# Centring one group on ScalarE alone, and bunching the reads of the routed results

**Profile.** One profiled execution on the slowest core, in us unless ns is written; L12 is line 12 of the kernel. 1 busy time (PEld: TensorE's weight loads), 2 busy tenths in 40 slices (PEclk: granted clock), 3 DMA queues, 4 the chain that ended last, 5 costly groups with the idle time before them and its releaser, 6 DMA issues.

```text
span 935.1 us, 19123 instructions
## 1 busy us (share of the span) xinstructions
PE 885.2 (95%) x5846; PEld 789.8 (84%) x5847; DVE 694.1 (74%) x2382; ACT 550.0 (59%) x1588; POOL 435.0 (47%) x569
## 2 busy tenths in 40 slices
PE   7789999889999899999999999999999998889998
PEld 3478999678778799899999998999989986779996
DVE  7876776688897776675787767878587765767786
ACT  4445555346555666765666766667468663555553
POOL 0672788560400554342333343555358781136672
PEclk9989999999999999999999999999999999889999
DMA  9232545460100010000000004993001134024475
GB/s 350 93 132 74 150 152 177 108 152 12 57 1 1 23 35 2 1 1 2 1 1 1 2 1 121 320 305 84 1 13 41 38 113 151 24 63 126 134 238 178
DMA packets 52451, 81.32 MB, mean 87 GB/s; under 512 B 5824, under 2 KB 37184, under 8 KB 52352
## 3 DMA queue, kind: packets, MB, share of 16 engines
q1 hardware_dynamic: 44672, 58.26, 20.6%
q0 software_dynamic: 7680, 21.83, 7.5%
HBM read 40.01 MB, written 40.06 MB: 86 GB/s over the span
## 4 chain that ended last, share of the span: by engine, by line
PE 73%; DVE 14%; ACT 6%; issue 4%; POOL 1%; DMA 1%; DVEq 0%; POOLq 0%; ACTq 0%
PE ps L782 36%; PE ps L787 30%; PE ps L1028 4%; DVE RR L1261 3%; ACT RR L1071 2%; PE ps L937 2%; PE ps L910 1%; DVE PA L1636 1%; DVE st L1302 1%; DVE FA L1261 1%; DVE PA L1261 1%; PE ps L825 1%; POOL yr L1765 1%; DVE RA L1261 1%; ACT RA L1071 1%
## 5 line engine op out<-in xcount | busy, mean ns | idle before, releaser
L1796 POOL TENSOR_SCALAR SP<-SP,RC 128x128 f32<-128x128 f32 (+1 forms) x256 | 192.3, 768 | 246.4 <-DVE RC L1685 246.2
L1261 DVE TENSOR_TENSOR RR<-ps,RR 128x256 fp32r<-128x256 f32 (+2 forms) x322 | 157.7, 525 | 71.0 <-ACT RR L1071 70.4
L787 PE MATMUL ps<-RR,RA 128*128 (+1 forms) x1002 | 177.3, 317 | 4.6 <-DVE RA L1261 4.3
L1071 ACT ACTIVATE RR<-ps 128x256 fp32r<-128x256 f32 (+2 forms) x322 | 137.1, 469 | 28.3 <-PE ps L782 26.0
L1230 ACT ACTIVATE SP<-SP,NB 128x128 f32<-128x128 f32 (+1 forms) x256 | 113.5, 445 | 67.4 <-DVE NB L1675 67.1
L787 PEld LDWEIGHTS ps<-RR,RA 128*128 128x128 f32 x1002 | 144.4, 190 | 8.9 <-issue 6.0
L782 PE MATMUL ps<-xh,RR 128*128 128x512 f32 x368 | 132.5, 404 | 0.0
L1636 DVE SCALAR_TENSOR_TENSOR PA<-R,IW,PA 128x128 f32<-128x128 f32 x240 | 94.3, 454 | 40.9 <-ACT R L1222 40.8
L1765 POOL DMA_INDIRECT yr<-FA,IDX x78 | 84.0, 1077 | 53.0 <-ACT FA L1071 20.2
L787 PE MATMUL ps<-RR 128*128 128x256 f32 x768 | 103.2, 284 | 2.3 <-DVE RR L1261 2.2
L787 PEld LDWEIGHTS ps<-RR 128*128 128x128 f32 x768 | 96.3, 190 | 3.4 <-DVE RR L1261 3.0
(11 more groups left out here) (236 smaller groups left out, 1921.5 us busy)
## 6 DMA issues: line engine op xcount, KB each, us to landing
xg<-stage SPq DMA_DIRECT2D x15, 1161.0 KB, 15.0
FA<-xg SPq DMA_DIRECT2D x78, 129.0 KB, 2.1
RAW<-wex_in SPq DMA_DIRECT2D x16, 352.0 KB, 7.1
RAW<-wex_in SPq DMA_DIRECT2D x16, 256.0 KB, 7.0
X<-yr POOLq DMA_DIRECT2D x6, 512.0 KB, 5.5
RAW<-yr SPq DMA_DIRECT2D x6, 512.0 KB, 5.4
RAW<-wsh_in SPq DMA_DIRECT2D x6, 384.0 KB, 7.6
X<-x_in SPq DMA_DIRECT2D x4, 512.0 KB, 5.0
```

The source lines that it names most:

```text
L787: return e.matmul(o, a, c, start=start, stop=stop, skip_group_check=True)
L1071: return e.activation(o, i, ACT.Copy)
L1261: return e.tensor_tensor(o, p, q, alu)
L1796: ins = e.tensor_scalar(SP[:, k, i, o:o + w], SP[:, k, i, o:o + w], RC[:, k, 2 * i + z:2 * i + z + 1], None, ALU.mult)
```

**Starting point.**

- time, median of 3 runs: 937.06 us (934.03 to 937.07)
- profiled execution, its own time: 937.07 us
- its span: 935.1 us
- TensorE matmul busy: 885.2 us (95%)
- VectorE busy: 694.1 us (74%)
- ScalarE busy: 550.0 us (59%)
- GpSimd busy: 435.0 us (47%)
- chain that ended last: PE 73%, DVE 14%, ACT 6%, issue 4%
- DMA over the span: 81.32 MB, mean 87 GB/s

**Reference program.**

```python
x = x + 0.5 * _L0_ffn_ref(_layernorm(x, axis=-1), ...)
x = x + _L0_attn_ref(_layernorm(x, axis=-1), ...)
x = x + 0.5 * _L0_ffn_ref(_layernorm(x, axis=-1), ...)

def _layernorm(x, axis=-1, eps=1e-05):
    m = jnp.mean(x, axis=axis, keepdims=True)
    v = jnp.var(x, axis=axis, keepdims=True)
    return (x - m) / jnp.sqrt(v + eps)

# the block, cut to its core: 8 experts, the best 2 per token, and a shared one
scores = jax.nn.softmax(x @ gate_w, axis=-1)
topk_w, topk_idx = jax.lax.top_k(scores, K)
comb = comb.at[jnp.arange(T)[:, None], topk_idx].add(topk_w)
g = jax.nn.silu(jnp.einsum('td,edh->teh', x, w_gate)) * jnp.einsum('td,edh->teh', x, w_up)
routed = jnp.einsum('teh,ehd,te->td', g, w_down, comb)
shared = jax.nn.silu(x @ sw_gate) * (x @ sw_up) @ sw_down
```

**Change tried.** Two lines of the list. The four rows of group 0 that "centre" normalizes ahead of the attention were shared between VectorE and ScalarE, two each; now ScalarE takes all four. And in the second routed part the reads of groups 0, 1 and 2 stood at steps 25, 26, 28, 29, 35 and 36 of the tile loop; now the four of groups 0 and 1 stand at step 25 and the two of group 2 at step 35.

```diff
-    yield from [(p, "a", 0, 4, 0) for p in ("stats", "rough", "moments")] + centre("a", 0, 0, "dve", "act") + [("gain", 0, 1, 0)]
+    yield from [(p, "a", 0, 4, 0) for p in ("stats", "rough", "moments")] + centre("a", 0, 0, "act") + [("gain", 0, 1, 0)]
...
     def fill5(j):
-        if j in (25, 26, 28, 29, 35, 36):
-            yield ("read", 1, *divmod((25, 26, 28, 29, 35, 36).index(j), 2))
+        if j in (25, 35):
+            yield from [("read", 1, g, r) for g in ((0, 1) if j == 25 else (2,)) for r in range(2)]
         elif j == 39:
             yield ("store", 0, 0)
```

**Forecast.** It took the turn to the shared block as bound by waits through VectorE and ScalarE (+1.2 us), and the reads as hidden behind busy TensorE (0): 937.06 + 1.2 = 938.3 us; predicted 938.2 us, between 934.8 and 941.0 us.

**Outcome.** New time over old: 1.0062, so slower.

| | before | after |
|---|---|---|
| time, median of 12 runs | 936.07 us (931.79 to 940.79) | 941.72 us (938.69 to 943.82) |
| ratio | | 1.0062, 95% interval 1.0046 to 1.0078 |
| profiled execution, its own time | 937.07 us | 940.23 us |
| its span | 935.1 us | 938.2 us |

The account below looks back on a forecast made before the run.

Parts of the forecast that it names:

- The centring: Turn from first routed stage to shared block: two more ScalarE activations start the transposes and all behind 1.1 to 1.2 us later.
- That hides the burst: End of second routed stage: the fetch behind the four bunched reads lands before its tile is needed, so 0 us.
- The landing: Fetch behind the bunched reads: 2 MB at 326 GB/s is 6.4 us, so it lands near 898 us.
- The slack: Tile loop of the second routed stage: the tile fetched behind the burst is needed near 900 us or later.
- Six tiles ahead: Tile loop of the second routed stage: a tile is fetched six tiles before use, at about 2.0 us each.
- The strongest way to the other side: Burst delays fetches and GpSimd's scatters, two or three tiles starve TensorE 2 us each: about 943 us; 6% slower by over 0.5%.

**Why the prediction was wrong.**

It said 938.2 us (934.8 to 941.0; its sum, 937.06 + 1.2, gives 938.3), with 6% for a loss over 0.5%. Measured were 941.72 us, 0.62% over before.

**Main cause.** The change bunches four reads of 512 KB right ahead of the fetch of a tile of 129 KB. With 2 MB in flight that fetch took 9.1 us instead of 4.5 us at most, its tile was due 4.7 us after the issue, and TensorE stood still for 4.3 us and then ran at half clock for 5.3 us. With the reads bunched alone, the centring left as it was, the kernel took 941.28 us against 934.49 us (ratio 1.0074, 1.0057 to 1.0092).

**The centring: the right path, priced too low.** It was said to cost 1.1 to 1.2 us, for two more activations of ScalarE on the path and nothing given back. ScalarE's part grew by 1.0 us (2.08 us for four activations, 1.09 us for two), and the transposes behind it began 0.93 us later. But from VectorE's last moment to the first activation of the scores the time grew by 1.77 us, from 17.88 to 19.65 us: TensorE's wait there grew from 2.07 to 3.05 us, and behind it the granted clock was down to 0.51, where it had stayed at 1.00. With the centring alone changed, this stretch grew by 1.42 us and the kernel took 1.4 us more (ratio 1.0013, 0.9997 to 1.0029).

**"That hides the burst": the step that failed.** The prediction put nothing for the reads: it let the fetch behind them land near 898 us and its tile be needed near 900 us, with the first read at 890.97 us, so 7 us against 9 us. Measured from the first read:

- *The landing was mis-sized:* 12.4 us in the changed kernel (886.75 to 899.12 us), 11.3 us with the reads alone. I had divided 2 MB by 326 GB/s and let it start at once. But the DMA engines were idle for about 1.2 us after the first issue. Then they also moved scatters and tiles: when fifteen of the fetch's sixteen parts had landed, at 896.6 us, 2.9 MB had gone through at 335 GB/s, of which the reads were 2.1 MB and the scatters 0.5 MB. And a transfer has landed only with its last part, which came 2.5 us after the fifteenth. With the reads alone the last came 1.4 us after the fourteenth.
- *The slack was mis-sized too:* 7.9 us, not 9 us. "Six tiles ahead" is not twelve microseconds in hand. SyncE issues the fetch of tile 32 only when tile 25 has left its buffer, and here first waits for a scatter and then issues the four reads. Of six tiles' time, 4.7 us were left when the fetch went out. (The 2.0 us per tile, taken from two fetches 1.74 us apart, were right: TensorE turns a tile every 2.0 us.)

By the first fifteen parts alone the tile would have been 1.9 us late, at 896.6 instead of 894.7 us; the last part made it 4.4 us.

**The strongest way to the other side was the one that came true.** It named starved tiles and 943 us, and got 6%. What it lacked is the clock: a single late tile was enough. With the reads bunched alone, a gap of 3.3 us and 6.3 us at half clock make 6.4 us of the 6.8 us. With the four reads issued one tile later, the profiled execution had a gap of 1.9 us with the clock at full behind it, and the kernel lost only 0.25% (0.05 to 0.44%).

**It is the bytes in flight.** Four reads of a quarter of the size, with the same issues and waits, cost 0.1% (-0.05 to 0.25%). Two bursts of 1 MB, three tiles apart, cost 0.12% (-0.05 to 0.28%), though the first of them had 1,024 of the four reads' 1,280 packets, so it isn't their number. Two reads moved to ScalarE's queue, so that only 1 MB stood ahead of the fetch in its own, still left it 8.4 us to land and the kernel at 940.09 us, 0.68% slower (0.44 to 0.93%). The Trainium skill's page "DMA: Bandwidth & Descriptors", section "Queues, rings and completion order", says that the queues of SyncE and ScalarE are rings on the same 16 DMA engines, and that each engine takes turns between the rings that have work. The trace agrees: from 893 to 894 us, with both at work, ScalarE's queue moved 77 packets and SyncE's 76. But a turn is not a share of bytes: ScalarE's packets were of 4 KB and SyncE's of 1 KB, 0.32 MB against 0.08 MB, so the other queue's 1 MB went largely ahead of the fetch.

**Not the average load.** In the kernel before the DMA engines were just as full, a share of 1.00 and 340 GB/s from 893 to 903 us, and TensorE missed nothing: there a fetch went out between the reads, and none had 2 MB ahead of it.

**What stays open.** The two halves measured alone add up to 0.87%, the change to 0.62%. The intervals (about 0.24% and 0.16% to either side) overlap, and no run here tells whether the rest is chance. In the one traced execution of the changed kernel the two places lose even 7.1 and 1.8 us, against 5.65 us between the medians. Nor does a run show why the last parts of the fetch came so late. In the kernel before, the last part of a fetch came at most 0.8 us after its eighth in this stretch; in the changed kernel it was 2.6 to 3.4 us for the five fetches behind the reads that can be read whole.

**What to carry to other kernels.**

Before moving bulk transfers together, look at the small transfer that is issued next. Its landing is the start, plus (the bytes ahead of it and those that other queues move meanwhile) / (the rate of the stretch), plus the delay of its slowest part. That must fit into the time from its issue to its use, not into the depth of the prefetch. A full DMA stretch is harmless while the small transfers go out between the large ones; another queue does not protect them. And price a pause of TensorE with the clock behind it: here a gap of 3.3 us cost as much again, and a gap of 1.9 us cost nothing more in the one execution traced.

**What the runs showed of the hardware that was not expected.**

- Moving two of four reads to a second hardware queue did not shorten the fetch behind them (8.37 us against 8.11 us). The two queues took turns by packets, 77 against 76 in 1 us, so the one with packets of 4 KB moved four times the bytes of the one with packets of 1 KB.
- The last of a fetch's sixteen parts came late behind the burst: 2.5 us after the fifteenth in the changed kernel, 1.4 us after the fourteenth with the reads alone, and 2.1 us after the thirteenth with the four reads issued one tile later, where the first thirteen were in time.
- The length of TensorE's wait does not tell by itself what the clock does. The granted clock was 0.50 after waits of 2.61, 3.05, 3.27 and 4.31 us and stayed at 1.00 after 1.86 us. But the same wait of 1.6 us ahead of the same transposes was followed by 1.00 in the kernel before (789.45 us) and by 0.50 from 788.5 to 791.7 us in the changed one (786.44 us), and with two reads on ScalarE's queue a wait of 2.71 us (31.64 us) was followed by 1.00. Behind the first four waits TensorE worked at half clock for between about 3 us (after the 3.05 us of the centring) and 6.3 us (after 3.27 us).
- The half clock behind the longer centring did add to the path: of the 1.77 us by which the stretch grew, 0.84 us came after the transposes had begun, though ScalarE's part had grown by 1.0 us only.
